# Attention and feed-forward layer on one core: projections in blocks of 512 rows, q and k from float32r splits

## What was changed

Projections go in 16 blocks of 512 rows (four per sequence). Each block's x is loaded by a transfer of its own, turned, projected to q, k and v, and its q and k rows are stored by four transfers of 256 KB (before: four of 1 MB for each sequence). For q and k, x and the weights are each split into a float32r part and the rest; the product is the sum of high x high, low x high and high x low, in float32r matmuls. ScalarE makes both the high part and the plain copy of the turned x, VectorE subtracts for the low part, and it splits the weights once at the start. v stays a float32 product of the plain copy. The next block is turned ahead of the current block's v. The 44 early chunks of pass 1 are placed in blocks 8 to 15, up to three pairs in each, and SyncE's order of issue is rearranged to go with the blocks.

```diff
 HALVES = [(n, c) for n in range(2) for c in range(KC)]
-XG = KC * NB
-QK = 2 * KC * NB
-VG = NT // 2
-SLOTS = XG + QK + VG
+QK = len(HALVES)
+VG = RT // 2
+BLOCK_SLOTS = QK + KC + VG
+NG = B * NB
 RING = 4
...
+        w_high = {n: sb(f"w{n}_high", [P, KC, D]) for n in names}
+        w_low = {n: sb(f"w{n}_low", [P, KC, D]) for n in names}
...
-        xT = sb("xT", [P, KC, S])
-        full = [sb(f"full{i}", [P, S]) for i in range(len(HALVES))]
+        xT = [x_room[:, 2 + i, 0:KC * N].rearrange("p (c n) -> p c n", c=KC) for i in range(2)]
+        x_high, x_low = ([sb(f"x_{part}{i}", [P, KC, N]) for i in range(2)] for part in ("high", "low"))
+        full = [sb(f"full{i}", [P, S]) for i in range(QK)]
...
+        def load_block(sp, g):
+            b, j = divmod(g, NB)
+            if b > 0:
+                sp.wait_ge(transposed, (g - NB + 1) * KC)
+            sp.dma_start(x_sb[:, j * RT:(j + 1) * RT, :],
+                         x[b, j * N:(j + 1) * N, :].rearrange("(t p) d -> p t d", p=P)).then_inc(x_in[j], 16)
+        def load_weight(sp, n):
+            sp.dma_start(w_sb[n][:, :, :], weights[n].rearrange("(c p) n -> p c n", p=P)).then_inc(w_in[n], 16)
         def load_inputs(sp):
             sp.dma_start(ident[:, :], identity_in).then_inc(ident_in, 16)
-            load_x(sp, 0)
-            for n in "qkv":
-                sp.dma_start(w_sb[n][:, :, :], weights[n].rearrange("(c p) n -> p c n", p=P)).then_inc(constants_in, 16)
+            load_block(sp, 0)
+            load_weight(sp, "q")
+            load_weight(sp, "k")
             for n in names:
                 sp.dma_start(bias_col[n][:, :], biases[n].rearrange("(c p) -> p c", p=P),
-                             allow_slow_non_contiguous=True).then_inc(constants_in, 16)
-            sp.dma_start(bv_rows[:, :], biases["v"].partition_broadcast(P)).then_inc(constants_in, 16)
-        def load_next_x(sp, b):
-            sp.wait_ge(transposed, b * XG)
-            load_x(sp, b)
-        def store_rows(sp, b):
+                             allow_slow_non_contiguous=True).then_inc(biases_in, 16)
+            load_block(sp, 1)
+            load_weight(sp, "v")
+            sp.dma_start(bv_rows[:, :], biases["v"].partition_broadcast(P)).then_inc(w_in["v"], 16)
+            load_block(sp, 2)
+            load_block(sp, 3)
+        def store_rows(sp, g):
+            b, j = divmod(g, NB)
             for i, (n, c) in enumerate(HALVES):
-                sp.wait_ge(full_ready, b * QK + (i + 1) * NB)
-                sp.dma_start(rows[b * H + c * HH:b * H + (c + 1) * HH, n, :, :], full[i][:, :]).then_inc(rows_stored[i], 16)
+                sp.wait_ge(full_ready, g * QK + i + 1)
+                sp.dma_start(rows[b * H + c * HH:b * H + (c + 1) * HH, n, :, j * N:(j + 1) * N],
+                             full[i][:, j * N:(j + 1) * N]).then_inc(rows_stored[j], 16)
...
-        def project_tile(pe, b, i):
-            n, c, j = tiles[i]
-            if b == i == 0:
-                pe.wait_ge(constants_in, 16 * 6)
-            if n == c == 0:
-                for ready in xT_ready:
-                    pe.wait_ge(ready, b * NB + j + 1)
-            bank = free_bank(pe, b * SLOTS + XG + i)
+        def project_tile(pe, g, i):
+            n, c = HALVES[i]
+            if g == 0 and c == 0:
+                pe.wait_ge(w_high_made, n + 1)
+                pe.wait_ge(w_low_made, n + 1)
+            product = free_bank(pe, tile_slot(g, i))
+            high, low = (w[names[n]][:, :, c * P:(c + 1) * P] for w in (w_high, w_low))
             for h in range(KC):
-                last = nc.tensor.matmul(bank, w_sb[names[n]][:, h, c * P:(c + 1) * P],
-                                        xT[:, h, j * N:(j + 1) * N], start=(h == 0), stop=(h == KC - 1))
+                if i == 0:
+                    pe.wait_ge(high_made, g * KC + h + 1)
+                nc.tensor.matmul(product, exact(high[:, h, :]), exact(x_high[g % 2][:, h, :]), start=(h == 0), stop=False)
+                nc.tensor.matmul(product, exact(low[:, h, :]), exact(x_high[g % 2][:, h, :]), start=False, stop=False)
+            for h in range(KC):
+                if i == 0:
+                    pe.wait_ge(low_made, g * KC + h + 1)
+                last = nc.tensor.matmul(product, exact(high[:, h, :]), exact(x_low[g % 2][:, h, :]), start=False, stop=(h == KC - 1))
             last.then_inc(projected, 1)
-        def project_values(pe, b, i):
-            bank = free_bank(pe, b * SLOTS + XG + QK + i)
+        def project_values(pe, g, i):
+            if g == i == 0:
+                pe.wait_ge(w_in["v"], 32)
+            if i == 0:
+                pe.wait_ge(xT_ready, (g + 1) * KC)
+            product = free_bank(pe, value_slot(g, i))
             for t in (2 * i, 2 * i + 1):
                 for h in range(KC):
-                    last = nc.tensor.matmul(bank[:, t % 2 * D:(t % 2 + 1) * D], xT[:, h, t * P:(t + 1) * P],
+                    last = nc.tensor.matmul(product[:, t % 2 * D:(t % 2 + 1) * D], xT[g % 2][:, h, t * P:(t + 1) * P],
                                             w_sb["v"][:, h, :], start=(h == 0), stop=(h == KC - 1))
             last.then_inc(v_projected, 1)
...
-        def copy_xT(eng, copy, b, c):
-            for j in range(NB):
-                g = j * KC + c
-                eng.wait_ge(transposed, b * XG + g + 1)
-                copy(xT[:, c, j * N:(j + 1) * N], banks[(b * SLOTS + g) % RING]).then_inc(xT_ready[c], 1)
+            pe.wait_ge(full_ready, NG * QK)
+            pe.wait_ge(v_ready, NG * VG)
+        def copy_turned(act, g):
+            for c in range(KC):
+                act.wait_ge(transposed, g * KC + c + 1)
+                turned = bank(turn_slot(g, c))
+                nc.scalar.copy(exact(x_high[g % 2][:, c, :]), turned).then_inc(high_made, 1)
+                nc.scalar.copy(xT[g % 2][:, c, :], turned).then_inc(xT_ready, 1)
...
-        def add_bias(act, b):
-            for i, (n, c, j) in enumerate(tiles):
-                if j == 0 and b > 0:
-                    act.wait_ge(rows_stored[i // NB], 16 * b)
-                act.wait_ge(projected, b * QK + i + 1)
+        def add_bias(act, g):
+            b, j = divmod(g, NB)
+            if b > 0:
+                act.wait_ge(rows_stored[j], 16 * QK * b)
+            for i, (n, c) in enumerate(HALVES):
+                act.wait_ge(projected, g * QK + i + 1)
                 bias, scale = (bq_scaled, SCALE) if n == 0 else (bias_col["k"], 1.0)
-                nc.scalar.activation(full[i // NB][:, j * N:(j + 1) * N], banks[(b * SLOTS + XG + i) % RING], ACT.Identity,
+                nc.scalar.activation(full[i][:, j * N:(j + 1) * N], bank(tile_slot(g, i)), ACT.Identity,
                                      bias=bias[:, c:c + 1], scale=scale).then_inc(full_ready, 1)
...
+        def split_weight(dve, n):
+            dve.wait_ge(w_in[names[n]], 16)
+            nc.vector.tensor_copy(exact(w_high[names[n]][:, :, :]), w_sb[names[n]][:, :, :]).then_inc(w_high_made, 1)
+            dve.wait_ge(w_high_made, n + 1)
+            nc.vector.tensor_tensor(exact(w_low[names[n]][:, :, :]), w_sb[names[n]][:, :, :], w_high[names[n]][:, :, :],
+                                    ALU.subtract).then_inc(w_low_made, 1)
+        def make_low(dve, g):
+            for c in range(KC):
+                dve.wait_ge(xT_ready, g * KC + c + 1)
+                nc.vector.tensor_tensor(exact(x_low[g % 2][:, c, :]), xT[g % 2][:, c, :], x_high[g % 2][:, c, :],
+                                        ALU.subtract).then_inc(low_made, 1)
...
-PAIRS_IN_VALUES = {2: (0, 2, 4, 6), 3: (0, 2)}
+FIRST_BLOCK = 8
+PLACES = (1, 3, 5)
...
-    def early_pair(b, tile, group):
-        places = [(2, i, None) for i in range(1, QK, 2)] + [(2, None, i) for i in PAIRS_IN_VALUES[2]]
-        places += [(3, i, None) for i in range(1, QK, 2)] + [(3, None, i) for i in PAIRS_IN_VALUES[3]]
-        if (b, tile, group) not in places:
+    def early_pair(g, place):
+        n = 2 * ((g - FIRST_BLOCK) * len(PLACES) + PLACES.index(place))
+        if n < 0 or n >= CH + FIRST:
             return []
-        n = 2 * places.index((b, tile, group))
         return [divmod(n, CH), divmod(n + 1, CH)]
...
-                first_phase["load_next_x"](sp, 1)
-                first_phase["store_rows"](sp, 0)
+                def block_ahead(g):
+                    first_phase["load_block"](sp, g + NB)
+                    first_phase["store_rows"](sp, g)
+                for j in range(NB):
+                    block_ahead(j)
                 load_rows(0)
                 load_rows(1)
+                first_phase["store_values"](sp, 0)
+                block_ahead(4)
                 sp.wait_ge(ones_set, 10)
+                block_ahead(5)
                 store_parts(0)
-                first_phase["store_values"](sp, 0)
-                first_phase["load_next_x"](sp, 2)
                 load_rows(2)
+                block_ahead(6)
                 store_parts(1)
```

(177 more changed lines are left out.)

## The program it belongs to

```python
Q = (x @ Wq + bq).reshape(B, S, H, Hd)      # B, S, H, Hd = 4, 2048, 16, 16
K = (x @ Wk + bk).reshape(B, S, H, Hd)
V = (x @ Wv + bv).reshape(B, S, H, Hd)
scores = jnp.einsum('bqhd,bkhd->bhqk', Q, K) * scale + alibi
attn = jax.nn.softmax(scores, axis=-1)
out = jnp.einsum('bhqk,bkhd->bqhd', attn, V).reshape(B, S, D) @ Wo + bo
x = layernorm(x + out)
x = layernorm(x + gelu(x @ U1 @ V1 + b1) @ U2 @ V2 + b2)
```

## Where the time went without the edit

| what | before |
|---|---|
| time, median of 3 (range) | 2843.82 us (2841.26 to 2847.38) |
| profiled execution, its own time / span | 2843.13 us / 2841.3 us |
| busy over the span: PE, DVE, ACT, POOL | 2801.4, 2595.6, 2401.2, 528.5 us |
| 0 to 20 us: PE, DVE, ACT busy | 11.29, 2.77, 4.53 us |
| 20 to 110 us: PE, DVE, ACT busy | 90.00, 17.57, 27.14 us |
| 110 to 200 us: PE, DVE, ACT busy | 89.97, 58.78, 23.08 us |
| 400 to 600 us (loop): PE, DVE, ACT busy | 199.50, 199.17, 188.91 us |
| DMA share, 20 to 200 us, lowest and highest 30 us | 0.35, 0.73 |

### Its profile

The page is one execution under the profiler, slowest core; times in us unless marked ns, Lnnn a source line. Parts: engine busy times, 40 slices in busy tenths (PEclk is TensorE's granted clock), DMA queues, the critical chain, the costliest instruction groups (busy, mean ns, idle before and its releaser), DMA issues. The chain is left out here.

```text
span 2841.3 us, 65184 instructions
## 1 busy us (share of the span) xinstructions
PE 2801.4 (99%) x26880; PEld 1279.9 (45%) x26880; DVE 2595.6 (91%) x2708; ACT 2401.2 (85%) x4419; POOL 528.5 (19%) x559
## 2 busy tenths in 40 slices
PE   8998999999999999999999999999999999999998
PEld 5553444444444444444444444444444444445665
DVE  1368999999999999999999999999999999993886
ACT  2228999999999999999999999999999999996444
POOL 3000111111111111111111111111111111103553
PEclk9999999999999999999999999999999999999999
DMA  5644333333333333333333333333333333324551
GB/s 186 214 176 140 100 99 92 93 95 96 96 100 97 96 101 101 100 95 96 94 93 97 96 99 96 98 101 101 99 93 99 93 93 96 94 62 143 148 149 45
DMA packets 210347, 302.79 MB, mean 107 GB/s; under 512 B 32832, under 2 KB 158272, under 8 KB 201568
## 3 DMA queue, kind: packets, MB, share of 16 engines
q1 hardware_dynamic: 210048, 298.61, 34.5%
HBM read 196.29 MB, written 102.76 MB: 105 GB/s over the span
## 5 line engine op out<-in xcount | busy, mean ns | idle before, releaser
L628 DVE TENSOR_REDUCE b_chunk_max<-pair 128x1 f32<-128x1024 f32 x2048 | 2362.4, 1217 | 43.1 <-PE pair L499 34.3
L592 ACT ACTIVATE b_probs<-pair 128x512 f32<-128x512 f32 x4096 | 2217.1, 596 | 168.9 <-PE pair L516 52.4
L529 PE MATMUL pair<-b_probs,b_v 128*32 128x256 f32 x16384 | 1309.5, 391 | 5.2
L516 PE MATMUL pair<-b_q,b_k 54*128 54x512 f32 x4096 | 1257.4, 537 | 0.2 <-ACT b_probs L592 0.2
L499 PE MATMUL pair<-b_k,b_q 54*128 54x512 bf16 x4096 | 795.7, 387 | 9.7 <-DVE b_chunk_max L628 8.8
L516 PEld LDWEIGHTS pair<-b_q,b_k 54*128 54x128 f32 x4096 | 666.0, 190 | 26.6 <-issue 9.9
L499 PEld LDWEIGHTS pair<-b_k,b_q 54*128 54x128 bf16 x4096 | 194.7, 93 | 850.3 <-issue 833.4
L529 PEld LDWEIGHTS pair<-b_probs,b_v 128*32 128x32 f32 x16384 | 324.4, 108 | 517.8 <-issue 271.0
L681 POOL TENSOR_TENSOR b_v<-b_v_room,b_zeros 128x256 f32<-128x256 f32 x64 | 46.9, 733 | 1863.1 <-DMA b_v_room<-v_rows 1749.2
L1092 ACT ACTIVATE b_probs<-pair,c_b_col 128x512 f32<-128x512 f32 x128 | 77.5, 688 | 58.7 <-PE pair L1033 58.5
L240 DVE TENSOR_TENSOR a_v<-pair,a_bv_rows 128x256 f32<-128x256 f32 x64 | 24.1, 417 | 78.0 <-PE pair L201 78.0
(11 more groups left out here) (52 smaller groups left out, 853.4 us busy)
## 6 DMA issues: line engine op xcount, KB each, us to landing
fine_parts<-b_fine SPq DMA_DIRECT2D x64, 512.0 KB, 12.5
b_k<-fine_parts SPq DMA_DIRECT2D x128, 256.0 KB
rows<-a_full SPq DMA_DIRECT2D x16, 1024.0 KB
b_row<-rows SPq DMA_DIRECT2D x64, 256.0 KB, 11.7
coarse_parts<-b_coarse SPq DMA_DIRECT2D x64, 256.0 KB, 8.4
b_q<-coarse_parts SPq DMA_DIRECT2D x128, 128.0 KB
b_k<-coarse_parts SPq DMA_DIRECT2D x128, 128.0 KB
b_q<-fine_parts SPq DMA_DIRECT2D x128, 128.0 KB
```

The lines of the kernel that those rows point to most:

```text
L516: nc.tensor.matmul(banks[bank_of[head, b]], exact(k2[par][a:a + R2, t * P:(t + 1) * P]), exact(q2[par][a:a + R2, j // 2 * N:(j // 2 + 1) * ...
L529: last = nc.tensor.matmul(banks[out_bank[head]][32 * j:32 * j + VW, half * VH:(half + 1) * VH], v2[head % 2][:, t * VW:(t + 1) * VW], prob ...
L592: nc.scalar.activation(probs[:, t % PR, j * N:(j + 1) * N], banks[bank_of[head, b]], ACT.Exp).then_inc(block_read, 1)
L628: nc.vector.tensor_reduce(chunk_max[head % 2][:, c:c + 1], scores1[c % 2][:, :], AX.X, ALU.max).then_inc(chunk_read, 1)
```

## Timing with the edit

The edit hardly moved the run time (-0.39%).

| what | before | after |
|---|---|---|
| time, median (runs) | 2842.09 us (8) | 2832.11 us (8) |
| ratio, 95% interval | | 0.9961 [0.9952, 0.9970] |
| profiled execution, its own time / span | 2843.13 / 2841.3 us | 2834.05 / 2832.3 us |
| busy over the span: PE, DVE, ACT, POOL | 2801.4, 2595.6, 2401.2, 528.5 us | 2786.7, 2610.8, 2423.4, 530.5 us |
| first pass-2 block (the loop begins) | 209.93 us | 201.32 us |

The kernel became 0.39% faster, 10 us. In the two profiled executions nearly all of the difference lies ahead of the attention loop, which begins 8.6 us earlier; what follows takes the same time within 0.4 us.

What follows compares the result with a forecast made beforehand. TensorE was taken to bound the projection stage, and VectorE's chunk maxima the unchanged attention loop after it. Savings of 29 + 4 - 14 = 19 us gave 2825 us, range 2807 to 2845 us in 8 of 10 cases.

Steps and rivals of the forecast that it cites:

- late operands: Projection stage: the first head's operands may land late, as blocks come sooner; no size given.
- TensorE sets the end: Projection stage: TensorE is busy throughout and sets its end; the attention loop begins only at 209.8 us.
- pass term: Projection stage, q and k: 384 float32r passes of 0.225 us take 86 us in place of 115; 29 us saved.
- VectorE term: Blocks 8 to 15: VectorE and TensorE wait for each other in order, costing 14 us over seven blocks.
- start term: Start of the kernel: starting on one block instead of on all inputs should give another 4 us.

## Review

### Why the forecast came true in direction but got only half its size

The forecast was 2825 us: 29 us from cheaper q and k passes, 4 us from an earlier start, 14 us given back to waits between VectorE and TensorE. Measured were 2832 us, 10 us less than before, inside the range. That is in part luck: the waits were put 10 us too high, and the first head's late operands, which cost 10 us, stood in no term of the sum.

**Main cause of the outcome.** The attention loop begins 8.6 us earlier (201.3 us in place of 209.9), and what follows takes as long as before. With q and k left in float32 and only the blocks kept, the loop begins at 204.7 us and the kernel is already faster than before (ratio 0.9979 [0.9969, 0.9989]): the blocks bring 5.2 us, the float32r passes 3.4. Of the 5.2 us, 3.4 are time that TensorE no longer waits at the start (5.3 us in place of 8.7). The times do not fix the share of the float32r passes as closely: the ratios 0.9979 and 0.9961 lie 5 us apart, and their intervals touch.

**What failed: "TensorE sets the end" was carried over to the kernel after.** It held before. After, the transfers have become a second limit. The forecast named late operands but gave them no price in the sum. The first head's operands cost 7.3 us of wait in block 8, where the first chunks of scores stand, and 2.7 us at the lower clock. With that wait taken away (operands issued earlier in SyncE's order), with VectorE's chunk maxima moved ahead of its subtractions, or with both, the ratio stayed at 0.996: the loop began at 197 us, after waits of 1.7 to 2.3 us for the first head's row maxima, which SyncE loads behind eight row stores, and in two of the three runs after a wait for x (2.0 and 6.0 us). With both moves and 8.4 MB of row stores left out, it began at 190.0 us and the kernel took 2823.5 us. So the row stores ahead of the loop hold it back by 7 us once TensorE's order is mended.

That the loop began 4 us earlier in those three runs and the time did not show it has two parts. In all three the granted clock is 0.50 for 6.8 to 10.2 us at the loop's start (1.00 in the kernel after), and from its start to the end of TensorE's first long wait the loop takes 75.6 to 76.8 us, in place of 74.1. The 1.6 to 2.6 us that are left are less than the intervals of the ratio resolve (some 4 us to either side).

**The pass term was mis-sized.** 450 ns for a float32 pass came from busy time over count, 225 ns for a float32r pass from one latency subtracted. Block against block on the timeline it is 429 and 241 ns (16 passes in 6.87 us, 24 in 5.79). A block shrinks from 11.19 to 9.92 us, 1.27 us, which makes 20 us in 16 blocks, not 29. Where they went, against float32 blocks: block 0 is 1.4 us later, blocks 1 to 8 save 8 x 1.27 = 10.2 us, the operands' wait with its clock costs 10.0, blocks 9 to 15 save only 7 x 0.72 = 5.0 (12.68 against 13.40 us each). Sum 3.8 us saved; measured 3.4.

**The VectorE term was right in kind and too large.** Blocks 9 to 15 save 0.55 us less each than blocks without chunks (0.72 against 1.27), 4 us in all, where 14 were forecast. Putting two chunk maxima ahead of the subtractions gave the 0.55 us back in blocks 9 to 13 (12.1 to 12.2 us in place of 12.68). So TensorE's own work in such a block was 12.1 us, forecast at about 11.4. The subtraction took 734 ns in the mean, estimated at 650: 0.69 us by itself, and up to 1.64 us in the two cases in which GpSimd worked on its splits at the same time.

**The start term was about right for the blocks** (5.2 us for 4), but with float32r block 0 is 1.4 us later again. TensorE waits 0.9 us for the splits of the weights and of x there. The rest is pace: its passes stay 0.43 us apart until the trace's first clock record, a rise to 1.00, which stands at 15.5 us here and at 11.0 us with float32 blocks. With both of the moves of order named above, which leave block 0 as it is, it stood at 8.8 us, and block 0's passes were done 2.1 us sooner (15.31 us in place of 17.43). So some 2 us of the loop's start in any one profile are chance, and they weigh on the split into 5.2 and 3.4 us. The run with the row stores left out had the late rise too, so behind block 0 it gained 9 us and not 7.

**What stays open.** Moving the row stores from SyncE's queue to ScalarE's, on top of both moves of order, made the kernel slower (ratio 1.0025) and stretched the landing of x from 13 to 24 us, so time to issue on SyncE is not the whole limit. Whether it is the bytes, the number of transfers (64 row stores for 16; 30,100 packets for 24,500 in the first 200 us) or the head operands between them was not separated: leaving stores out took away bytes, transfers and time to issue together. Nor was it tried to load the row maxima ahead of the eight stores in front of them; with both moves of order that could take away the wait of 1.7 us for them, not the one of 6.0 us for x.

### What to carry to other kernels

When the engine that sets a stage's end gets cheaper work, look in the trace for the next limit, and price it: here the row maxima left for SBUF 20 us ahead of the loop before, and under 3 us ahead of it after. A wait removed is a gain only if nothing else ends shortly behind it; three such removals here moved the loop by 4 us and the time by less than could be measured. And take the cost of pipelined matmuls from the distance of their starts over a whole block, not from busy time over count.

### What the runs showed of the hardware

- A float32r matmul of 512 columns at full clock starts 0.23 to 0.24 us after the one before it, and a 128x128 weight load for each (about 200 ns) runs in that time; a float32 one takes two passes of 429 ns.
- At the start of the kernel after, from 8 to 15 us, the passes lie 0.43 us apart, as they do after the wait in block 8, although the windows view has 1.00 for the granted clock there: the trace's first clock record stands at 15.45 us, and the view has 1.00 for the time ahead of it. The distance of starts, 0.43 us as at the reading of 0.50 behind block 8's wait and 0.23 us from 15.6 us on, tells the level: 1.2 GHz first, 2.4 GHz then. The Trainium skill, "TensorE: Matmul & The Clock Gate", section "Wait — 56ns, not 53.3ns?", has 426.7 ns between starts at 1.2 GHz for 512 columns; the trace agrees with 0.43 us. It has 215.7 ns at 2.4 GHz, and there the measurement, 0.23 to 0.24 us, differs and decides. The window of that start, columns as above:

```profile
8.00:15.00 7.00, 6.47 (x15) 4.38 (x15) 2.68 (x4) 1.95 (x4) 6.99 (x7) 1.00 1.05 381
```

- A VectorE subtraction of 128x512 float32 values took 0.68 to 0.69 us by itself, and up to 1.75 us while GpSimd split rows at the same time (168 to 171 us, with VectorE's chunk maxima moved ahead of its subtractions).
- The first 200 us move 38 to 39 MB before, after and in all experiments that keep the row stores, 190 to 196 GB/s at a mean DMA share of 0.59 to 0.63. That mean is no ceiling, as the window above has 381 GB/s; and a share well below one did not mean that transfers landed soon.
